# Two graph layers on one core: what the second layer's gathers wait for

### Which function is being tuned?

```python
h = jnp.maximum(_layernorm(x, axis=-1), 0.0)
x = x + _L0_gnn_ref(h, ..., edge_index, edge_type_200)   # attention over each node's edges
h = jnp.maximum(_layernorm(x, axis=-1), 0.0)
x = x + _L1_gnn_ref(h, src, dst)

def _L1_gnn_ref(feats, src, dst):                        # the second layer
    msgs = feats[src]
    agg = jax.ops.segment_sum(msgs, dst, num_segments=n_nodes)
    deg = jax.ops.segment_sum(jnp.ones_like(dst, dtype=feats.dtype), dst, num_segments=n_nodes)
    return jnp.where((deg > 0)[:, None], agg, feats)
```

### What does the change do?

GpSimd's wait ahead of a unit's five gathers is another one. From unit 8 on it waits until unit u - 7 has been summed (`L2.y` at u - 6), where it waited until unit u - 8 had been normed (`L2.nrm` at u - 7). Units 1 to 7, which waited for nothing, now wait until the five gathers of the unit ahead have landed. Unit 0 still waits for nothing. The first layer is as it was.

```diff
                 def gather2(u):
-                    wait(pool, L2.nrm, u - XE2 + 1)
+                    if u >= XE2:
+                        pool.wait_ge(L2.y, u - XE2 + 2)
+                    elif u > 0:
+                        pool.wait_ge(gathered.sems[u - 1], landed2(u - 1))
                     pool.sem_inc(turns, 1)
                     for k in range(tiles2(u)):
```

### What does the profiler show before the change?

The page is one execution under the profiler, slowest core; times in us unless marked ns, Lnnn a source line. Parts: engine busy times, 40 slices in busy tenths (PEclk is TensorE's granted clock), DMA queues, the critical chain, the costliest instruction groups (busy, mean ns, idle before and its releaser), DMA issues.

```text
span 1713.3 us, 35246 instructions
## 1 busy us (share of the span) xinstructions
PE 1471.7 (86%) x11747; PEld 1305.2 (76%) x11747; DVE 1481.6 (86%) x4127; ACT 1363.5 (80%) x3541; POOL 1232.4 (72%) x1042
## 2 busy tenths in 40 slices
PE   1589999999999999999999981788878887777787
PEld 0589999999999999999999971566656565556555
DVE  6679999999999999999999884788878888788886
ACT  0678888889898989898989842688778887778786
POOL 5778887778877788877778006777777777777771
PEclk9999999999999999999999995898998999999999
DMA  4565666666666666666665554477777777777764
GB/s 108 166 169 138 184 171 173 173 176 173 181 172 178 174 182 175 181 180 179 176 180 159 158 144 107 128 204 206 198 203 188 203 206 202 199 202 195 193 169 116
DMA packets 468073, 298.68 MB, mean 174 GB/s; under 512 B 34205, under 2 KB 436743, under 8 KB 467892
## 3 DMA queue, kind: packets, MB, share of 16 engines
q1 hardware_dynamic: 433876, 243.28, 51.8%
q0 software_dynamic: 34016, 53.16, 12.6%
HBM read 206.87 MB, written 104.34 MB: 182 GB/s over the span
## 4 chain that ended last, share of the span: by engine, by line
PE 50%; POOL 30%; issue 10%; DVE 5%; ACT 1%; DMA 1%; POOLq 0%; SPq 0%; DVEq 0%
POOL xe L1103 21%; POOL xn L1103 7%; PE c_p L1582 7%; PE c_p L1583 6%; PE t_p L1568 6%; PE c_p L1585 5%; PE t_p L1567 4%; PE y_p L1598 3%; PE y_p L1600 3%; PE t_p L1570 3%; PE y_p L1601 3%; PE y_p L1599 3%; PE t_p L1569 3%; PE c_p L1586 2%; PE c_p L1587 2%
## 5 line engine op out<-in xcount | busy, mean ns | idle before, releaser
L1093 POOL DMA_INDIRECT xe<-in_x,idx_t x516 | 707.1, 1370 | 189.9 <-issue 146.7
L1103 POOL DMA_INDIRECT xe<-x_d,idx x369 | 373.7, 1013 | 145.3 <-issue 145.3
L1197 DVE BATCH_NORM_STATS2 st<-xn 128x6 f32<-128x256 f32 x855 | 315.6, 414 | 35.8 <-DMA xn<-x_d,idx 25.8
L1488 ACT ACTIVATE an<-xn,nbias,rstd 128x128 f32<-128x128 f32 x783 | 326.5, 482 | 1.0 <-DVE nbias L1231 1.0
L1505 ACT ACTIVATE cs<-xn,nbias,rstd 128x128 f32<-128x128 f32 x782 | 310.1, 479 | 0.0
L1197 DVE BATCH_NORM_STATS2 st<-xe 128x6 f32<-128x256 f32 x482 | 186.9, 413 | 86.1 <-DMA xe<-x_d,idx 86.1
L1491 ACT ACTIVATE ae<-xe,nbias,rstd 128x128 f32<-128x128 f32 x522 | 226.2, 482 | 0.0
L1582 PE MATMUL c_p<-w1a,th 128*128 128x129 f32 x1044 | 216.0, 289 | 0.0
L1583 PE MATMUL c_p<-w1b,th 128*128 128x129 f32 x1044 | 202.7, 276 | 0.0
L1307 DVE TENSOR_SCALAR sel<-row,plc_t,alpha 128x256 f32<-128x256 bf16 x522 | 190.8, 406 | 3.4
L1618 PEld LDWEIGHTS t_p<-cs 128*128 128x128 f32 x768 | 115.7, 241 | 100.1 <-DVE cs L1318 99.2
(11 more groups left out here) (195 smaller groups left out, 3473.5 us busy)
## 6 DMA issues: line engine op xcount, KB each, us to landing
xn<-in_x SPq DMA_DIRECT2D x130, 384.0 KB, 6.9
x_d<-xn SPq DMA_DIRECT2D x130, 384.0 KB, 7.3
xn<-x_d SPq DMA_DIRECT2D x194, 256.0 KB, 4.6
out<-xn SPq DMA_DIRECT2D x194, 256.0 KB, 3.1
plr<-place_d SPq DMA_DIRECT2D x65, 256.0 KB
tyr<-types_d SPq DMA_DIRECT2D x65, 256.0 KB
xe<-in_x,idx_t POOLq DMA_INDIRECT x522, 4.7
xe<-x_d,idx POOLq DMA_INDIRECT x369
```

The costliest lines, as they stand in the source:

```text
L1093: nc.gpsimd.indirect_dma_start(out=xe_of(u)[:, e, :], out_offset=None, in_=x, in_offset=bass.IndirectOffsetOnAxis(ap=idx_t[:, j:j + 1], ax ...
L1103: nc.gpsimd.indirect_dma_start(out=xe2_of(u)[:, k, :], out_offset=None, in_=x1_d, in_offset=bass.IndirectOffsetOnAxis(ap=idx2[:, j:j + 1], ...
L1197: return v.bn_stats(st[:, j % 2, c:c + 2, :].rearrange("p c t -> p (c t)"), rows_.rearrange("p r d -> p d r"))
L1488: a(an[:, u % 2, i, :], xs_of(u)[:, i, :], ACT.Relu, bias=nbias[:, j % 2, c:c + 1], scale=rstd[:, j % 2, c:c + 1])
```

### How fast was the old version?

| what | value |
|---|---|
| median of 3 runs | 1717.02 us |
| the profiled execution | 1718.46 us, span 1713.3 us |
| busy share of the span: PE, DVE, ACT, POOL | 86%, 86%, 80%, 72% |
| chain that ended last, largest shares | PE 50%, POOL 30%, issue 10% |
| gathers of the second layer (L1103) | 489, median 0.997 us, first start 1036.9, last 1679.3 |
| longest idle time before one of them, from 1230 us on | 0.3 us |
| 1300 to 1400 us: PE, DVE, ACT, POOL busy | 79.06, 80.73, 78.68, 76.84 us |
| 1060 to 1090 us: PE, DVE, ACT, POOL busy | 17.49, 16.56, 14.63, 23.00 us |

### What happened to the run time?

New time over old: 1.0085, so slower.

The changed kernel took 1731.49 us (median of 7 runs, 1728.89 to 1733.84), beside 1717.07 us for the kernel before in the same comparison. The ratio is 1.0085, 95% interval 1.0074 to 1.0097: slower by 14.4 us. The forecast was 1726.5 us with a range to 1731.0 us. The direction and the place were right; the forecast rise of 9.5 us was too small by a third.

A forecast was written before the change was run, and what follows sets the result against it. The prediction took GpSimd's issuing of gathers to bound the second layer: 1717.0 + 9.1 us for seven landing waits + about 0.5 us for later restarts = 1726.6 us, nothing for sums waits. It expected 1726.5 us, within 1722 to 1731 us.

The forecast's parts named there:

- GpSimd's gathers set the end of the second layer: Second layer: gathers every 1.30 us from 1037 us to the last unit bound it; a pause between two adds to the end.
- Nothing gave the loss back: Downstream of the pauses: GpSimd has no idle time later that it could lose, so nothing gives them back.
- the price of one landing wait: Units 1 to 7: next gather's old start to VectorE's release, 1.17 + 5 x 1.2 + 1.89 = 9.1 us in all.
- That allowance: Units 1 to 7: about 0.5 us in all if GpSimd takes up work later after a wait than VectorE.
- The other term: Units 1 to 7: GpSimd standing still until VectorE's release by the landing, 9.1 us in all.
- a stand that ended with the landing: Forecast for the wait moved before the second gather: stand ends at 2.50 us, landing waits cost nothing, 1717 us; no chance given.
- a fixed price for each wait: Forecast for the wait moved before the second gather: an unmet wait costs about 1.95 us anywhere, 1731 us; no chance given.
- the wait for sums brings nothing and costs nothing: From unit 8 on: the wait for the sum of unit u - 7 should be met when reached.
- the tightest phase of a batch of three: Unit 60's first gather at 1430.92 us waits for unit 53's sum, done at 1426.45 us: 4.5 us to spare.
- a sum at the slow clock: Unit 53's sum, before unit 60's first gather: some 1.5 us longer at the slow clock, and still fits.
- The strongest way to the other side: GpSimd's longer gathers: fewer outstanding transfers remove about 7 us, giving about 1719 us; faster 3%, within 0.2% 6%.

### Why the prediction had the cause right and the size wrong

**The main cause.** Before each of units 1 to 7 GpSimd stands until the gathers of the unit ahead have landed and then has to start up again. Each stand takes 1.95 us, 13.7 us in seven. Together with one pause of 0.6 us that came beside them, that is, within 0.1 us, the 14.2 us by which the stretch up to unit 8's first gather grew, and the kernel took 14.4 us more. With these seven waits alone, and the old wait for norms from unit 8 on, it took 13.4 us more than before (ratio 1.0078, 1.0063 to 1.0093). With the waits for sums alone it took the time of before (0.9998, 0.9989 to 1.0007).

**Right: GpSimd's gathers set the end of the second layer, so a pause between two of them is a pause of the kernel.** The prediction read this from a chain of waits that ran through the gathers from 1037 us to the last units. The pace behind the pauses did not change: from unit 8's first gather to the last one it took 590.29 us before and 589.78 us after. Nothing gave the loss back. The share of busy time would not have said it, since from 1300 to 1400 us GpSimd was busy for 76.84 us and VectorE for 80.73 us. What said it was that from 1230 us on GpSimd's longest pause before a gather was 0.3 us, the gap that every gather has.

**Wrong: the price of one landing wait.** The prediction took it as the time from where the next gather had started to where VectorE was released by the landing: 1.17 us, five times about 1.2 us, and 1.89 us, 9.1 us in all, and allowed about 0.5 us for GpSimd taking up its work later than VectorE. That allowance is the term that was mis-sized. GpSimd's next gather starts 0.75 us after VectorE is released by the same landing. It did so at all seven units (0.75 or 0.76 us), and 7 x 0.75 = 5.3 us stands where 0.5 us had been put. The other term came out a little below its forecast: by the way to VectorE's release the seven waits sum to 8.4 us and not 9.1 us, mainly since unit 6's rows took 3.19 us to land in the kernel before and 2.54 us in the changed one. One wait is thus 2.50 us (last gather's start to landing) + 0.75 us - 1.30 us (the distance that there would have been anyway) = 1.95 us. Seven times that is 13.7 us, and 1717 + 13.7 = 1730.7 us, beside 1731.5 us measured.

**The same 0.75 us in a second place.** Where the wait was moved between a unit's first and second gather, the landing came before GpSimd had reached its turn: VectorE was released at 1044.25 us, and the second gather would have been due at 1044.40 us. It started at 1045.00 us, 0.75 us after the release and 0.60 us late. Five of its seven waits cost 0.6 us each. That kernel took 5.5 us more than before (ratio 1.0032, 1.0020 to 1.0043), where a stand that ended with the landing would have cost nothing and a fixed price for each wait 13.7 us. A wait that had been met some 5 us earlier cost nothing (ratio 0.9999, 0.9990 to 1.0009). So the 0.75 us is not the price of a wait instruction. The runs fit a lead that the next gather needs before its recorded start, and that lies under the gathers ahead of it as long as its wait is met early enough: met 0.15 us ahead of its turn a gather came 0.60 us late, met 0.36 us ahead (a wait for a sum, below) 0.43 us late, met about 5 us ahead not at all. What fills these 0.75 us no run shows.

The Trainium skill bears on this in "Perfetto Trace Analysis", section "DMA Instruction — SWDGE (GPSIMD)": an instruction of this kind moves from the wait queue to the cores' queues only once its semaphores are satisfied, and the descriptors are generated after that. The traces here agree in the order: the record of a gather begins only after the landing it waits for, 0.75 us after VectorE's release. The page has no figure for the step, and 0.75 us is this case's number.

**The landing itself**, up to VectorE's release, took 2.50 us from the start of unit 0's last gather (2.46 to 2.56 us in the seven units); before the change it was 2.47 to 2.58 us for units 0 to 5 and 3.19 us for unit 6. The Trainium skill ("DMA: Bandwidth & Descriptors", section "Anatomy of one DMA — SWDGE (gpsimd) path") gives about 2.0 us of fixed cost per transfer, most of it completion and not setup. An estimate from its formula for the 64 KB of one gather is 2.15 us. The trace's 2.50 us, which holds the recorded 1.00 us of the gather, is of that size.

**Right: the wait for sums brings nothing and costs nothing.** The prediction read 4.5 us (4.47) to spare in the tightest phase of a batch of three. The waits for sums alone gave a ratio of 0.9998. The reserve can be used up, though. In that run one sum began 1.56 us later, against the gather that waits for it, than in the phase that the prediction took as the tightest, and took 5.49 us instead of 2.94 us at a granted clock of 0.50. That left 4.47 - 1.56 - 2.55 = 0.36 us, less than the 0.79 us from the sum's recorded end to the gather, and the gathers were held up by 0.43 us. The prediction had allowed 1.5 us for a sum at the slow clock; this one took 2.55 us more, and the kernel before has such sums too (5.36 to 5.49 us). Once in 90 units, that is below what the times can show. The kernel with the moved wait had one such sum too, again of 5.49 us, with the same 0.79 us behind it.

**The strongest way to the other side did not happen.** It was that fewer transfers in flight would shorten the longer gathers, some 7 us over the steady 1.30 us. From unit 8's first gather to the last that stretch shortened by 0.5 us in the changed kernel (590.29 to 589.78 us, one profiled execution each). With the waits for sums alone it took 588.61 us, and exactly as much with the old waits for norms, so the waits for sums are not what shortens it.

**Still open.** In the changed kernel, and in both others that held unit 2's gathers up at a landing, a pause of unit 2 was 0.6 to 1.4 us longer than the landing accounts for. The profile names no releaser. The kernels whose waits were met or absent do not show it in unit 2, though one of them has a lone pause of 0.55 us, also without a releaser, in unit 12. Whether it belongs to restarting the engine was not tried.

### What carries over to other kernels?

Price a wait on the engine that issues the gathers from the start of its last gather to the start of the next one, not to where another engine sees the landing: here 2.50 us to land and 0.75 us to start again, against the 1.30 us that two gathers are apart anyway. Where the issuing engine has no longer gap anywhere behind the wait, as here, expect such a pause to go to the end in full, even if its busy share is no higher than that of the others. A wait that had been met about 5 us ahead cost nothing here, so where a landing has to be waited for, try one that lies a unit further back.

### What did the runs show of the hardware that was not expected?

- A gather on GpSimd whose wait is released late starts 0.75 us after VectorE is released by the same semaphore (0.75 or 0.76 us at seven landings in the changed kernel), and 0.79 us after the recorded end of a late sum on TensorE, once in each of two other kernels (such ends are modelled). With waits met in time two gathers follow each other with 0.30 us between them.
- The releaser that the profile names before a gather can be one that held nothing up. Fourteen gathers of the changed kernel are put down to a sum on TensorE, each with an idle time of 0.3 us, the same as where nothing is waited for, and none of them has a wait ahead of it in the program. The length of the idle time decides, not the name.
- The same 24 matmuls took 2.94 us at a granted clock of 1.00 and 5.49 us at 0.50.
